# A routed two-layer block in which the gated recurrence moves from between two expert stages into their block loops

### What does this kernel compute?

```python
def layer0(x):
    xn = layernorm(x)
    return x + attention(xn) + experts(xn)        # up * gelu(gate), 8 experts, top 2 by softmax(xn @ gate_w.T)

def mingru_layer(x, Wz, bz, Wh, bh):              # in logarithms in the reference; this is the same sum
    z = sigmoid(x @ Wz.T + bz)
    v = g(x @ Wh.T + bh)                          # g(u) = u + 0.5 if u >= 0 else sigmoid(u)
    # h[t] = (1 - z[t]) * h[t-1] + z[t] * v[t],  h[-1] = 0.5
...
def layer1(x):
    xn = layernorm(x)
    return x + mingru(mingru(xn)) + experts1(xn)  # gelu(xn @ W1 + b1) @ W2 + b2, top 2 by cosine scores
```

### What was edited?

The function `sequences` is gone from all engines. The 16 units of the recurrence are spread over the block loops, one unit every second slot from slot 21 of stage 1 and from slot 28 of stage 2, each with TensorE in its slot, ScalarE one and two slots later and VectorE three slots later; the outputs follow in later slots, the last of a half in the next stage. The sigmoids are written as tanh, with factors folded into the weights. The slots of the boundary work are moved up (for instance the adds of stage 1 from 6 to 10 to 4 to 6), the scatters begin at slot 23 (was 29) and slot 33 (was 35), two and one to a slot in turn. Results are read back into four buffer pairs, which the ring of two replaces. Square roots of the second layer norm, of the attention's layer norm and of the router's norms are computed on VectorE from a bit pattern and three Newton steps, where ScalarE took a Sqrt. The bias of the attention's output projection is added on VectorE while it empties the bank; before, a matmul with a row of ones added it.

```diff
--- before.py
+++ after.py
...
-LATER = 4
-SCATTER_FROM = (0, 0, 29, 35)
-RESULTS_AT = ((), (3, 3, 6, 8), (3, 3, 7, 9), (3, 3, 7, 9))
-RESULTS_ADD_AT = (7, 8, 11, 12)
-STORE_AT = (12, 14, 16, 18)
-ADD_ATTENTION_AT = (27, 29, 31, 33)
-O_ROOT_AT = (22, 38)
+SCATTER_FROM = (0, 0, 23, 33)
+RESULTS_AT = (None, 2, 3, 3)
+RESULTS_ADD_AT = (5, 6, 8, 9)
+STORE_AT = (13, 14, 15, 16)
+ADD_ATTENTION_AT = ((27, 29, 31, 33), (5, 7, 9, 11))
+O_SCALES_AT = (21, 37)
 O_NORM_AT = (24, 2)
-O_ADD_AT = (30, 32, 34, 36)
-AT = {1: dict(add=(6, 7, 9, 10), moments=(8, 11), root=12, scales=(13, 13), evens=(14, 14),
-              odds=(14, 14, 14, 15, 15, 15, 16, 16), xT=(15, 16, 17, 17), xT_evict=(16, 17, 18, 18),
-              proj=(17, 18, 19, 19), proj_evict=(18, 19, 20, 20), squares=(19, 20, 21, 21), norms=21, norm_root=22,
-              scaled=23, pace=7, ranks=25, gap=25),
-      2: dict(add=(7, 8, 11, 12), moments=(9, 13), root=14, scales=(15, 16), evens=(16, 17),
-              odds=(16, 16, 17, 17, 18, 18, 19, 19), xT=(18, 19, 20, 20), xT_evict=(19, 20, 21, 21),
-              proj=(20, 22, 22, 23), proj_evict=(21, 23, 23, 24), squares=(22, 24, 24, 25), norms=25, norm_root=26,
-              scaled=28, pace=6, ranks=30, gap=30)}
+AT = {1: dict(add=(4, 4, 6, 6), moments=(5, 7), scales=8, mine=(9, 9, 10, 10), theirs=(9, 9, 10, 10),
+              xT=(10, 11, 11, 12), xT_evict=(11, 12, 12, 13), proj=(12, 13, 14, 15), proj_evict=(13, 14, 15, 16),
+              squares=(14, 15, 16, 17), scaled=17, pace=7, ranks=20, gap=20),
+      2: dict(add=(5, 6, 9, 10), moments=(7, 11), scales=13, mine=(14, 14, 15, 15), theirs=(14, 15, 15, 16),
+              xT=(15, 16, 16, 17), xT_evict=(16, 17, 18, 19), proj=(17, 18, 19, 20), proj_evict=(18, 19, 20, 21),
+              squares=(19, 20, 21, 22), scaled=23, pace=5, ranks=27, gap=27)}
+GRU_FROM = (NB + 21, 2 * NB + 28)
+GRU_OUT_AFTER = (8, 12, 16, 18)
...
-        yr = [part(big, E * F + 1024 * k, S, 2) for k in range(2)]
+        yr = [part(big, E * F + 1024 * k, S, 2) for k in range(HG)]
         y_tail = [part(wsb, 1024 * k, S, 2) for k in range(HG)]
 
         def result(r, p):
-            return yr[r % 2][p] if r < LATER * (NS - 1) else y_tail[r % LATER][p]
+            return yr[r % HG][p] if r < HG * (NS - 1) else y_tail[r % HG][p]
...
+        def gru_slot(k):
+
+            a, i = divmod(k, B)
+            return GRU_FROM[a] + 2 * i
+
+        def gru_units(slot, behind):
+
+            return [k for k in range(2 * B) if gru_slot(k) + behind == slot]
+
+        def gru_outs(slot, behind):
+
+            return [g for g in range(B) if GRU_FROM[g // HG] + GRU_OUT_AFTER[g % HG] + behind == slot]
...
+                if r < HG * (NS - 1):
+                    after(sp, y_added, r - HG + 1)
                 for p in range(2):
                     sp.dma_start(group(result(r, p), 0), res_rows[:, p * NT + g * TPS:p * NT + (g + 1) * TPS, :])\
-                        .then_inc(y_in[r % 2] if s < NS - 1 else y_last[k], 16)
+                        .then_inc(y_in[k] if s < NS - 1 else y_last[k], 16)
...
+                    if s < 2 and b in ADD_ATTENTION_AT[s]:
+                        add_attention(s * HG + ADD_ATTENTION_AT[s].index(b))
+                    if s == 1 and b == 1:
+                        pool.wait_ge(prod_ready, NT)
+                        pool.wait_ge(state_psum, B * (TPS - 1))
+                        pool.wait_ge(qT_psum, B)
+                        pool.memset(b2r, 0.0).then_inc(b2r_zero, 1)
+                    if s in (1, 2) and b >= SCATTER_FROM[s + 1]:
+                        for _ in range(2 - (b - SCATTER_FROM[s + 1]) % 2):
+                            if sent < 2 * HT:
+                                scatter(s + 1, sent)
+                                sent += 1
...
-                    mm(bank[M_BANK][:, cols(j)], ones[0:1, 0:P], boutr[:], start=True, stop=False)
-                    ins = mm(bank[M_BANK][:, cols(j)], aT[:, cols(j)], wout[:], start=False, stop=True)
+                    ins = mm(bank[M_BANK][:, cols(j)], aT[:, cols(j)], wout[:], start=True, stop=True)
...
+                    if b < NB:
+                        recurrence(n)
...
+            def gru(k):
+
+                l, g = order[k]
+                a, i = divmod(k, B)
+                if i == 0:
+                    pe.wait_ge(ranks_read, a + 3)
+                    pe.wait_ge(proj_ready, (a + 1) * HG)
+                after(pe, gru_tanh, 2 * k - 1)
+                after(pe, gru_read, k - 1)
                 if l:
-                    pe.wait_ge(gru_scan, order.index((0, g)) + 1)
-                rhs = xnT[:, cols(g, S)] if l == 0 else gh1[g % 2]
-                mm(bank[4 + 2 * l], wz[:, cols(l)], rhs, start=True, stop=True)
-                mm(bank[5 + 2 * l], wh[:, cols(l)], rhs, start=True, stop=True).then_inc(gru_psum, 1)
+                    pe.wait_ge(gru_scan, unit[0, g] + 1)
+                rhs = gh1[g % 2] if l else xnT[:, cols(g, S)]
+                mm(bank[4], wz[:, cols(l)], rhs, start=True, stop=True)
+                mm(bank[5 + k % 2], wh[:, cols(l)], rhs, start=True, stop=True).then_inc(gru_psum, 1)
...
+                mm(bank[7], combT, b2r[:, cols(g % HG, S)], start=True, stop=False, skip_group_check=True)
                 for j in range(TPS):
-                    ins = mm(bank[Y_BANK][:, cols(j)], gh2[g % 2][:, cols(j)], ident[:], start=False, stop=(j == TPS - 1),
+                    ins = mm(bank[7][:, cols(j)], gh2[g % 2][:, cols(j)], ident[:], start=False, stop=(j == TPS - 1),
                              skip_group_check=True)
                 ins.then_inc(gruT_psum, 1)
...
+            def recurrence(slot):
+
+                for k in gru_units(slot, 0):
+                    gru(k)
+                for a in range(2):
+                    if slot == GRU_FROM[a] + 7:
                         xpose_comb(a)
+                for g in gru_outs(slot, 0):
                     gru_out(g)
...
+            def gru_update(k):
+
+                l, g = order[k]
+                act.wait_ge(gru_psum, k + 1)
+                same = [i for i in range(k) if order[i][1] % 2 == g % 2]
+                if same:
+                    act.wait_ge(gru_scan, same[-1] + 1)
+                fn(gz[g % 2], bank[4], ACT.Tanh, bias=bzh[:, l:l + 1], scale=0.5).then_inc(gru_tanh, 1)
+
+            def gru_value(k):
+
+                l, g = order[k]
+                fn(gs[g % 2], bank[5 + k % 2], ACT.Tanh, bias=bzh[:, 2 + l:3 + l], scale=0.25).then_inc(gru_tanh, 1)
+
+            def gru_keep(k):
+
+                g = order[k][1]
+                act.wait_ge(gru_tanh, 2 * k + 1)
+                fn(ga[g % 2], gz[g % 2], ACT.Identity, bias=bzh2[:, 2:3], scale=-0.5)
+
+            def gru_raise(k):
+
+                g = order[k][1]
+                act.wait_ge(gru_tanh, 2 * k + 2)
+                fn(gs[g % 2], gs[g % 2], ACT.Identity, bias=ones[:, 0:1]).then_inc(gru_act, 1)
...
+            def inverse_root_bits(r, value, t, half):
+
+                c.add(v.tensor_scalar(half, value, -0.5, None, ALU.mult))
+                c.link(v.tensor_scalar(t.bitcast(i32), value.bitcast(i32), 1, None, ALU.logical_shift_right))
+                c.link(v.tensor_scalar(r.bitcast(i32), t.bitcast(i32), -1.0, ROOT_SEED, ALU.mult, ALU.add))
+                for _ in range(3):
+                    c.link(v.tensor_tensor(out=t, in0=r, in1=r, op=ALU.mult))
+                    c.link(v.tensor_tensor(out=t, in0=t, in1=half, op=ALU.mult))
+                    c.link(v.scalar_tensor_tensor(out=r, in0=t, scalar=1.5, in1=r, op0=ALU.add, op1=ALU.mult))
...
+            def evict_o(g):
+                dve.wait_ge(o_psum, g + 1)
+                v.tensor_tensor(out=group(attn_o, g), in0=group(bank[M_BANK], 0),
+                                in1=boutb[:].unsqueeze(1).to_broadcast([P, TPS, D]), op=ALU.add).then_inc(o_ready, 1)
...
-                dve.wait_ge(o_root, a + 1)
-                rstds(a * HT, (a + 1) * HT).then_inc(o_rstd, 1)
+                c.add(variances(sto, a * HT, (a + 1) * HT))
+                rstds(a * HT, (a + 1) * HT, bits=True).then_inc(o_rstd, 1)
...
+            def gru_step(k):
+
+                l, g = order[k]
+                s = g % 2
+                dve.wait_ge(gru_act, k + 1)
+                v.scalar_tensor_tensor(out=gs[s], in0=bank[5 + k % 2], scalar=bzh2[:, l:l + 1], in1=gs[s],
+                                       op0=ALU.add, op1=ALU.max).then_inc(gru_read, 1)
+                dve.wait_ge(gru_read, k + 1)
+                c.link(v.scalar_tensor_tensor(out=gz[s], in0=ga[s], scalar=-1.0, in1=gs[s], op0=ALU.add, op1=ALU.mult))
+                if l:
+                    after(dve, gruT_psum, g - 1)
+                elif unit[0, g] >= 2 and (1, g - 2) in unit:
+                    dve.wait_ge(gru_psum, unit[1, g - 2] + 1)
+                v.tensor_tensor_scan(out=(gh2 if l else gh1)[s], data0=ga[s], data1=gz[s], initial=-1.0,
```

(113 more changed lines are left out.)

178 lines of the change are left out of this document (52 added, 126 removed).

### What did one profiled run look like?

How to read it: one execution, slowest core, us unless ns; L and a number is a source line. 1 busy time by engine, 2 the same in 40 slices (tenths; PEclk the granted TensorE clock), 3 DMA queues, 4 the chain that set the end, 5 groups by cost and what they waited for, 6 DMA issues and landing times.

```text
span 802.7 us, 14486 instructions
## 1 busy us (share of the span) xinstructions
PE 656.1 (82%) x4177; PEld 536.8 (67%) x4177; DVE 432.1 (54%) x908; ACT 294.9 (37%) x694; POOL 379.5 (47%) x387
## 2 busy tenths in 40 slices
PE   2583589999999999899889966598888666699991
PEld 1461278878877778899889922287777523588880
DVE  5659958657977664337246435237447252343332
ACT  2231232222233333456553343144663341244440
POOL 7177348766754553133224775023333776043441
PEclk9857789999999999799999977589999996699996
DMA  9641335434333434879767412257443211378625
GB/s 280 241 153 51 89 102 145 138 115 126 106 117 83 120 99 120 143 231 350 238 190 214 147 49 58 27 169 235 125 134 107 78 47 50 98 242 246 185 86 169
DMA packets 92827, 114.44 MB, mean 143 GB/s; under 512 B 21193, under 2 KB 66834, under 8 KB 92370
## 3 DMA queue, kind: packets, MB, share of 16 engines
q1 hardware_dynamic: 81872, 93.81, 40.1%
q0 software_dynamic: 9088, 18.76, 6.8%
q10 hardware_dynamic: 1794, 0.95, 0.5%
HBM read 87.37 MB, written 26.11 MB: 141 GB/s over the span
## 4 chain that ended last, share of the span: by engine, by line
PE 71%; DVE 15%; ACT 6%; issue 5%; DMA 1%; SPq 1%; DVEq 0%; POOL 0%; ACTq 0%; POOLq 0%
PE ps L751 18%; PE ps L772 16%; PE ps L758 8%; PE ps L622 8%; PE ps L733 3%; PE ps L805 2%; PE ps L823 2%; PE ps L825 2%; PE ps L806 2%; DVE scr L1477 2%; PE ps L666 2%; PE ps L665 2%; PE ps L585 2%; DVE scr L1470 1%; PE ps L600 1%
## 5 line engine op out<-in xcount | busy, mean ns | idle before, releaser
L510 POOL DMA_INDIRECT results<-fsc x156 | 154.2, 988 | 304.7 <-ACT fsc L972 292.5
L751 PE MATMUL ps<-fsc,wsb 128*128 128x128 f32 x1248 | 177.8, 288 | 3.0 <-ACT fsc L978 2.6
L751 PEld LDWEIGHTS ps<-fsc,wsb 128*128 128x128 f32 x1248 | 159.4, 200 | 9.1 <-issue 3.9
L504 POOL DMA_INDIRECT sorted_tokens<-xn,dst x128 | 133.8, 1045 | 40.3 <-issue 32.7
L1430 DVE TENSOR_TENSOR fsc<-ps,b1T 128x512 f32<-128x512 f32 x78 | 54.0, 692 | 108.5 <-PE ps L751 103.0
L1425 DVE TENSOR_TENSOR fsc<-ps,fsc 128x512 f32<-128x512 f32 x78 | 53.7, 689 | 84.4 <-PE ps L758 76.7
L772 PE MATMUL ps<-big,fsc 128*128 x624 | 87.1, 283 | 12.1 <-ACT fsc L972 10.8
L972 ACT ACTIVATE fsc<-ps,fsc 128x128 f32<-128x128 f32 x156 | 56.1, 359 | 96.5 <-PE ps L772 95.3
L772 PEld LDWEIGHTS ps<-big,fsc 128*128 128x128 f32 x624 | 76.8, 193 | 17.9 <-issue 17.1
L758 PE MATMUL ps<-fsc,wsb 128*128 128x128 f32 x624 | 85.2, 281 | 1.3 <-DVE fsc L1425 1.3
L982 ACT ACTIVATE fsc<-fsc 128x512 f32<-128x512 f32 x78 | 49.2, 630 | 95.8 <-DVE fsc L1430 95.7
(11 more groups left out here) (199 smaller groups left out, 816.8 us busy)
## 6 DMA issues: line engine op xcount, KB each, us to landing
wsb<-in_gu SPq DMA_DIRECT2D x78, 512.0 KB, 3.9
wsb<-in_w SPq DMA_DIRECT2D x78, 256.0 KB, 3.3
fsc<-sorted_tokens SPq DMA_DIRECT2D x156, 65.0 KB, 3.4
big<-results SPq DMA_DIRECT2D x24, 256.0 KB, 3.5
sorted_tokens<-wsb SPq DMA_DIRECT2D x2, 2535.0 KB, 11.4
results<-fsc POOLq DMA_INDIRECT x156
x<-in_x SPq DMA_DIRECT2D x4, 512.0 KB, 7.6
dw<-in_dw SPq DMA_DIRECT2D x1, 2048.0 KB, 18.6
```

The lines of the kernel that those rows point to most:

```text
L504: pool.indirect_dma_start(lists[a], bass.IndirectOffsetOnAxis(ap=dst[2 * s + k][:, i % HT:i % HT + 1], axis=0), xn[:, t * ROW:(t + 1) * RO ...
L510: pool.indirect_dma_start(res_d, bass.IndirectOffsetOnAxis(ap=xg[n % NXG][:, TAG:TAG + 1].bitcast(u32), axis=0), yb[n % NYB], None).then_i ...
L751: ins = mm(bank[at][:, cols(fc)], ws[n % NWS][:, cols(fc)], xgT[n % NXT], start=True, stop=True)
```

### How long did it take before?

| what | value |
|---|---|
| time, median of 3 runs | 803.59 us (802.13 to 807.47) |
| profiled execution, its own time | 804.39 us |
| its span | 802.7 us |
| PE busy | 656.1 us (82%) |
| DVE busy | 432.1 us (54%) |
| ACT busy | 294.9 us (37%) |
| POOL busy | 379.5 us (47%) |
| chain that ended last | PE 71%, DVE 15%, ACT 6%, issue 5% |

### What did the forecast say?

TensorE was taken to bound stage 0 and be nearly always busy in the stages taking the recurrence, with scatters setting the gaps. Stage 0, two halves and boundary: 13 + 20 - 2 + 7 = 38 us off, 766 us, range 742 to 786.

### What happened to the run time?

The edit cost 0.95% of the run time.

The kernel with the change takes 811.91 us (median, 811.03 to 814.85) beside 804.74 us for the kernel before (802.13 to 807.47): ratio 1.0095, 95% interval 1.0051 to 1.014. It is slower by about 1%; the profiled execution has 811.03 us and a span of 809.3 us.

What follows compares the result with a forecast made beforehand.

Steps and rivals of the forecast that it cites:

- Stage 0 without the bias matmuls: In stage 0, bound by TensorE, the attention projection's bias matmuls go and VectorE has room for the eviction: 13 us saved.
- The recurrence doesn't vanish: In the stages, where TensorE is nearly always busy, each half of the recurrence adds 25 us, perhaps 22 us after slack.
- The gaps stay as long as the scatters: Between stages, the next stage waits for 32 scatters; 8 and 23 remain, so the gaps become 19 and 39 us.
- the landing, token load and first transposes: In each gap, after the remaining scatters (11 and 31 us), these add some 8 us before the next stage.
- The earlier and shorter boundary should recover 7 us: In stages 1 and 2, fewer table loads and round trips for roots recover part of TensorE's idle time, 7 us together.
- The rival of the forecast: In-order recurrence steps delay every block's Gelu, product and eviction, scatters fall behind: 825 us; slower by over 1% had 0.04.

### Why was the forecast wrong?

The forecast was 766 us with a range of 742 to 786 us; 811.9 us was measured. The main cause of the outcome is the boundary work of stages 1 and 2 (adds, layer norm, router, routing). Its new form and its earlier, crowded slots made the parts of these stages that lie ahead of the recurrence 40 us longer (20.5 and 19.6 us, measured by the rows of scattered results that GpSimd issues, one for each block). With the recurrence left out of both kernels the same parts were still 32 us longer (18.7 and 13.5 us), and the rest of the two stages another 10 us. That took back what was won: 20.7 us in stage 0, and 57 us in the gaps between the stages against 44.5 us more in the slots that now hold the recurrence.

Point by point:

- **Stage 0 without the bias matmuls, forecast -13 us: right, and too small.** It measured -20.7 us. The other kernels with the same stage 0 took 321.3 to 324.7 us up to the first result of stage 1, the kernel before 342.0 us (340.9 us with the recurrence left out of it), so the gain is 17 to 21 us. The forecast took 13.5 us for the bias matmuls, which is 56 of them; all 64 took 15.5 us. It also left out the projection matmuls that alternate with them: a single one fell from 326 to 275 ns, and the busy time of all 64 from 15.6 to 8.5 us. 15.5 + 7.1 = 22.6 us. Table loads of ScalarE went from stage 0, too; what they are worth there wasn't measured.
- **The recurrence doesn't vanish, forecast 22 us for each half, 44 us in the stages: right in size, in part by luck.** The slots that hold it grew by 23.1 + 12.0 + 9.4 = 44.5 us. But with the recurrence left out of the changed kernel those slots shrank by only 17.6 + 7.6 + 9.3 = 34.5 us; some 10 us of the growth are not the recurrence. The whole kernel became 47.7 us shorter, because 10 us more fell in the two gaps.
- **The gaps stay as long as the scatters, forecast 19 and 39 us between the stages: right for the first, short for the second.** The first shrank by 43.3 us (42 forecast), the second by 13.9 us (20 forecast). The step that missed is the landing, token load and first transposes, taken as 8 us for either gap: recurrence steps that belong three slots behind their matmuls stayed behind the gap. From the last scatter's end to the first result of stage 3 it took 20.6 us, and 12.8 us with the recurrence left out. The timeline of the changed kernel shows units (a unit is one layer of one sequence) whose matmuls, at L831, had run before the gap, while VectorE sat idle for 45.48 us and took the next step (L1468) only after the bias add of the first block of stage 3 (L1458), with TensorE waiting for what followed:

```profile
628.83 1.91 PE L831 MATMUL ps<-scr,wz 128*128 128x512 f32 x2
...
638.42 1.02 PE L831 MATMUL ps<-xnT,wz 128*128 128x512 f32 x2
...
684.97 0.69 DVE L1458 TENSOR_TENSOR fsc<-ps,b1T 128x512 f32<-128x512 f32 x1 [45.48 <-PE ps L769]
685.58 0.74 DVE L1468 SCALAR_TENSOR_TENSOR scr<-ps,bzh,scr 128x512 f32<-128x512 f32 x1
...
688.40 0.69 ACT L1016 ACTIVATE scr<-ps,bzh 128x512 f32<-128x512 f32 x1 [2.07 <-DVE scr L1476]
...
689.13 1.44 PE L831 MATMUL ps<-scr,wz 128*128 128x512 f32 x2 [2.50 <-ACT scr L1016]
```

  TensorE was free in that gap (6.89 us busy of 41 us) and the recurrence was paid in stage 3, where it isn't free. With the recurrence left out, the kernel before took only 34 us less, though the recurrence stood alone for 120 us: the scatters ran under it. Moved into the blocks it costs 48 us. So having it there rather than in the gaps costs some 14 us, with an uncertainty of about 6 us from the intervals of the runs.
- **"The earlier and shorter boundary should recover 7 us": this step failed, by 47 us.** It counted the table loads and round trips that go, and not what the pieces put in their place, nor that VectorE and ScalarE work in order, so that a longer piece delays the product or the eviction of the running block and TensorE with it: between 300 and 640 us TensorE waited 11.5 us for VectorE's products (1.3 us before) and 20.4 us for ScalarE's evictions of the results (10.0 us before). Three pieces were measured; each difference is uncertain by about 4 us. With the attention adds of GpSimd moved from slots 5 to 11, where VectorE adds results, to slots 12 to 15, the kernel took 806.1 us: 5.8 us less. With the router's projections in two pairs of banks again it took 803.0 us: 8.9 us less; with a single pair TensorE had waited 9.2 us for ScalarE's evictions of the projections. With one Newton step for three in each root it took 804.4 us: 7.6 us less. The first two together gave 794.9 us, 17.0 us less than with the change and 1.2% less than the kernel before (0.9837 to 0.9931).
- **Moving the boundary up is worth about nothing here.** With its slots and the scatters put back to about where they were, and the recurrence begun five and three slots later, the time was 811.2 us: stages 1 and 2 were 29.5 us shorter (about 6 us of that, by estimate, is two units and an output that left them), and the gaps and stage 3 were 27 us longer. Up to the recurrence the stages were still 17 us longer than in the kernel before, so the new form of the work costs time at the old slots, too.
- **The rival of the forecast**, that recurrence steps in the in-order streams delay every block (825 us): the time ended near it, but mostly by another mechanism. Without the recurrence the changed kernel took 764.2 us, only 5.4 us less than the kernel before without it (769.6 us), in spite of the 20 us won in stage 0. 32 of the 40 us of stretch were there without it.

VectorE's adds with two operands in SBUF took 2.45 and 1.64 us beside GpSimd's adds and 0.68 us elsewhere; each of these stretched adds ended 0.55 us after an operation of GpSimd. Its product, which reads one operand from PSUM, stayed at 0.68 us with a GpSimd add under way for all of its time, as here in stage 0 of the changed kernel:

```profile
198.33 1.27 POOL L535 TENSOR_TENSOR x<-x,betab 128x512 f32<-128x512 f32 x1
198.80 0.68 DVE L1453 TENSOR_TENSOR fsc<-ps,fsc 128x512 f32<-128x512 f32 x1
```

The Trainium skill, "SBUF — State Buffer", section "SBUF: two separate sides", says that VectorE and GpSimd hold a pair of SBUF ports in turn, each for a whole instruction, and that a VectorE operation with two SBUF inputs is among those which need it while GpSimd reads SBUF. By that rule GpSimd's adds hold VectorE up and the product isn't touched; the trace agrees. Which of the two had the ports first can't be read from the trace: VectorE's stretched adds are recorded as starting up to 0.6 us before GpSimd's operation, and end after it all the same.

What stays open: of the 40 us of stretch the three pieces account for at most about 22 us (5.8 + 8.9 + 7.6; part of the last falls in stage 0, and the first and the last may share time, since GpSimd's adds also stretched Newton steps; all three together weren't run). The rest wasn't taken apart. Loading the results at several slots in place of one is not it (810.8 us). TensorE's largest wait, 20.4 us for ScalarE's evictions of the results, is where to look: none of the three edits lowered it (21.1 to 23.7 us).

### What carries over to other kernels?

Before work is moved out of a gap, leave it out and measure: what stands alone in a profile for 120 us may cost 34 us, if another engine's queue needs the gap anyway, and the gap can then be the cheapest place for it. Side work in the loop of an in-order engine is priced by its latency in that stream, with semaphores, and not by the busy share of the engine; VectorE was busy for 55% of the span, and still 24 small dependent operations fewer in the stages and 12 fewer in stage 0 made the kernel 7.6 us shorter. When work moves to an idle engine, look at what the others do in those very slots.

### What did the runs show of the hardware?

- Adds of 128x512 fp32 on VectorE, with both operands in SBUF, went from 0.68 to as much as 2.45 us beside GpSimd's adds, and an operation on 128x16 from 0.17 to 1.98 us. That an operation on 16 elements to a partition can lose as much as one on 512 was not expected.
- A bias matmul with weights of one row took 321 ns and the full ones between took 326 ns; without the bias matmuls a full one took 275 ns. The 64 full ones kept TensorE busy for 15.6 and 8.5 us.
- In dependent operations of 128x16 each link took 0.21 us for 0.17 us of work.
- The granted clock was lower where the small waits were more: stage 1 without recurrence had 0.98 and 0.93 in the two kernels, with 13.1 and 35.6 us of idle time, and nearly the same matmuls (1083 and 1093) took 126.94 and 131.43 us.
